# A decoder layer on one core: inputs laid out features first, values centred on GpSimd during self-attention

## The chip, the cores and the metric

The kernel runs on one core of one Trainium2 chip. The metric is the device time in microseconds, the median of three timed runs. Beside the timed runs one execution was recorded by the profiler; it is longer than the timed ones, and its durations are the ones that are read below. The engines are PE (TensorE, with PEld for its weight loads), DVE (VectorE), ACT (ScalarE), POOL (GpSimd) and SP (SyncE, which here issues DMAs only). Each executes its own list of instructions in order and waits for the others by semaphores.

## The reference, cut to what matters

The layer has 64 sequences of 64 tokens of 128 features: `x`, and a context `ctx` of the same shape. It is a post-norm decoder layer of three parts.

```python
x = layernorm(x + attn(x))          # 8 heads, d_qk 64, d_v 16, relative-position bias conv[h, clip(j-i)]
x = layernorm(x + mlstm(x, ctx, ctx))
x = layernorm(x + shared(x) + sum_over_top2(gate * expert(x)))     # 1 shared, 8 routed experts

# mlstm (q = x, k = v = ctx), 4 heads of 32 features
gin = concat([q, k, v]);  ig = gin @ w_igate.T + b_igate;  fg = gin @ w_fgate.T + b_fgate
D   = exp(log_D - max(log_D))       # log_D: cumulated log_sigmoid(fg) plus ig, lower triangle
C   = (q k^T / sqrt(32)) * D;  h = C / max(|sum C|, exp(-max log_D)) @ v
out = (h - mean(h)) / sqrt(var(h) + eps) * (1 + ln_weight)        # per head
```

As the head's mean of `h` is taken off at the end, the kernel takes the mean of each head's 32 features off `v` beforehand: these are the centred values.

## The kernel before, in words

The 4096 tokens are 32 tiles of 128 (two sequences each), in eight groups `g` of four tiles (512 tokens). `tok` (called `tkr` in the trace) holds token rows: 128 partitions, 32 tiles, rows of 130 floats of which 128 are the features.

Stage A is self-attention, one group after the other. For group `g`: SP loads the token rows (`load_x`, L316; each load from the third on waits for the one two before it or earlier by the count of `ld_tok`). PE turns the four tiles to features first, four transposes into bank 7 (`x_turn`, L1069). ACT copies the bank to `xT` or `x1T` (`x_evac`, L682) and makes the rounded high part (`x_hi`, L678); POOL makes the low part (`x_lo`, L463), and adds the output bias to the token rows (`bias_in`, L469). Then come eight heads of projections (`z_mm`, L1079 to 1081, three matmuls of 512 columns for each half), which are evacuated (`z_evac`, L686) for scores (L1102), softmax on DVE (bias L1647, maximum L1650, subtraction L1651, and L1656, L1657 behind the values product), exponentials on ACT (L691), prob_turn (L1122), heads (L1132) and the output projection (`proj`, L1085), which DVE adds to the token rows.

The engines' lists interleave the groups by hand: while PE does the scores of group `g` it also does the `z_mm` of `g+1`, `x_turn(g+2)` stands ahead of `proj(g, 0)`, and ACT's `x_evac(g+2)` and `x_hi(g+2)` stand between the exponentials and the `probT` copies of group `g`. An instruction that waits thus holds all that stands behind it on its engine.

Stage B is the mLSTM cross-attention from about 151 us, group by group again, with the routing work of earlier groups between. SP loads a group's context rows (`context`, L353), PE turns them (`turn_ctx`, L1208), ACT copies them to `cT` (`turned_ctx`, L724), PE makes the gates from `xT` and `cT` (L1231, L1235), and the centred values are made by PE and ACT for groups 0, 5 and 7 (`centred`, L1222, a product with the matrix `cen`; `values`, L734) and by DVE for the others:

```python
bst(dve.tensor_reduce(vsum[:, :], c3, AX.X, ALU.add))                   # head_sums, L1960
stt(vals..., spread(vsum...), -1.0 / DH, c3, ALU.mult, ALU.add)         # values_d, L1964
```

After it come the shared FFN, routed experts in pairs of slots, and the last layernorm with the output in eight DMAs.

The small inputs are prepared on the chip: the bias rows by a detour through DRAM (`conv_pad`, read back as a Hankel form `hankel`, turned by a matmul with `flip`, L1257), the wide gate weights by three small transposes (L1250) and copies, and `cen` by POOL (L480 to 485). All of these, the token loads, the fillers `slots` (L339), the weights `sup`, `sdn` (256 KB each) and `wdn` (2 MB, L342), and the context are issued by SP into one queue; ACT's own queue carries `w_qk`, `w_v` and `w_out`.

Of the kernel before, what the change touches and what calls it, by code (L numbers as in the profile page):

```python
# [46 lines left out]
N_CONST, N_TABLES, N_MASK = 16, 26, 17  # L47
# [28 lines left out]
def decoder_layer(nc, x, ctx_in, w_qk, w_v, w_out, b_out, conv, w_ig, b_ig, w_fg, b_fg, ln_w,  # L76
                  sh_up, sh_down, ro_up, ro_down, router_w, out):
# [32 lines left out]
    bout = sb("bout", [P, D])  # L110
# [8 lines left out]
    cpad = sb("cpad", [H, P])  # L119
    cin = sb("cin", [H, 2 * MAXPOS + 1])  # L120
    bias = sb("bias", [P, H, S])
    gw = sb("gw", [2 * NH, 3 * D])
    gwT = sb("gwT", [P, 3, 2 * NH])
    HR = P // GT
    wg = [sb(f"wg{n}", [P, 2, HR]) for n in range(2)]
    bi = sb("bi", [P, 1])
    bf = sb("bf", [1, P])
    lnw = sb("lnw", [P, D])
    rw = sb("rw", [P, E])

    flip = sb("flip", [S, P])
# [28 lines left out]
    vals = [sb(f"vals{n}", [P, GT, NH, DH + 1]) for n in range(2)]  # L160
# [15 lines left out]
    cen = sb("cen", [P, P])  # L176
# [91 lines left out]
    al_ok = [sem(f"al_ok{k}") for k in range(GT)]  # L268

# [41 lines left out]
    def _(sp):  # L311
        def load_x(g):
            r = slice(g * GT, g * GT + GT)
            if g > 1:
                sp.wait_ge(s["ld_tok"], 16 * (g - 1))
            sp.dma_start(tok[:, r, :], x_tok[:, r, :]).then_inc(s["ld_tok1" if g == 1 else "ld_tok"], 16)  # L316
        load_x(0)
        sp.dma_start(cin[:, :], conv).then_inc(s["ld_conv"], 16)
        sp.wait_ge(s["cpad_ok"], 3)
        sp.dma_start(conv_pad, cpad[:, :]).then_inc(s["stored"], 16)  # L320
        load_x(1)
        sp.dma_start(gw[0:NH, :], w_ig).then_inc(s["ld_gw"], 16)
        sp.dma_start(gw[NH:2 * NH, :], w_fg).then_inc(s["ld_gw"], 16)
        sp.wait_ge(s["stored"], 16)
        sp.dma_start(hankel, bass.AP(tensor=conv_pad.tensor, offset=0, ap=[[1, S], [P, H], [1, S]])).then_inc(s["ld_hank"], 16)
        for dst, src in ((bi[:, :], bass.AP(tensor=b_ig.tensor, offset=0, ap=[[0, P // NH], [1, NH], [1, 1]])),
                         (bf[:, :], bass.AP(tensor=b_fg.tensor, offset=0, ap=[[0, 1], [0, P // NH], [1, NH]])),
                         (rw[:, :], router_w),
# [17 lines left out]
        def context(g):  # L346
            if g > 0:
                sp.wait_ge(s["cs_ok"], 16 * g)
            if g > 1:
                sp.wait_ge(s["cT_ps"], g - 1)  # L350
# [1876 lines left out]
```

## Time and profile before

| | |
|---|---|
| time, median of 3 runs | 446.7 us (446.43 to 446.93) |
| span of the profiled execution | 470.2 us (23.5 above the median; the page has no other time of this execution) |
| mean granted TensorE clock | 0.969 |
| PE, PEld busy | 437.5 (93%), 375.8 (80%) |
| DVE, ACT, POOL busy | 315.0 (67%), 295.0 (63%), 189.0 (40%) |

The span goes from the first to the last instruction of the profiled execution. A share of busy time is a mean over the three stages, whose limits differ; what a place is worth is read from the stretch that it stands in.

### The profile page before, as it was taken

What the parts mean: (1) busy time and instruction counts of PE and PEld (TensorE: products, weight loads), DVE (VectorE), ACT (ScalarE), POOL (GpSimd) and SP (SyncE); (2) the same over time, 40 slices, a digit from 0 to 9 for tenths busy, and PEclk for the clock granted to TensorE, in tenths of its full rate; (3) what the DMA queues carried; (4) which work ended last, traced back from release to release, by engine and by line L of the source; (5) the groups of instructions that cost most, each with busy time, mean ns of one, the idle gap of its engine ahead of it and who ended that gap; (6) DMA issues with size and microseconds to landing.
All of it is one profiled execution on the core that took longest, in us unless ns stands there. A gap on an engine that the chain in (4) does not pass through costs nothing.

```text
span 470.2 us, 14331 instructions
## 1 busy us (share of the span) xinstructions
PE 437.5 (93%) x5094; PEld 375.8 (80%) x5095; DVE 315.0 (67%) x999; ACT 295.0 (63%) x649; POOL 189.0 (40%) x220
## 2 busy tenths in 40 slices
PE   8999999999998999999989999989778999899994
PEld 7688888888877667766658999978767998799963
DVE  5678888888888789887864787455434434343974
ACT  5678777867675989877648853444344554136654
POOL 5622022016200122227575655456656555545430
PEclk9999999999999999979798999998999999989999
DMA  4352324900000052111121252112212222224536
GB/s 124 93 148 57 101 54 114 238 25 2 3 25 1 26 185 89 47 44 46 58 64 58 64 130 70 52 45 77 70 56 72 76 68 75 77 58 158 194 100 197
DMA packets 47774, 38.11 MB, mean 81 GB/s; under 512 B 5104, under 2 KB 40944, under 8 KB 47712
## 3 DMA queue, kind: packets, MB, share of 16 engines
q1 hardware_dynamic: 42672, 27.64, 21.5%
q0 software_dynamic: 4320, 8.92, 5.6%
q8 instruction: 40, 0.66, 0.6%
q10 hardware_dynamic: 720, 0.72, 0.5%
q14 instruction: 22, 0.18, 0.1%
HBM read 19.30 MB, written 16.34 MB: 76 GB/s over the span
## 4 chain that ended last, share of the span: by engine, by line
PE 66%; DVE 15%; ACT 6%; issue 6%; another core or an unknown queue 5%; DVEq 1%; DMA 1%; ACTq 0%
PE bank L1419 6%; PE bank L1506 6%; PE bank L1464 5%; PE bank L1474 5%; PE bank L1292 3%; PE bank L1314 3%; PE bank L1295 3%; DVE negmax L1650 2%; DVE prob L1647 2%; PE bank L1132 2%; PE bank L1079 2%; PE bank L1122 2%; PE bank L1081 2%; PE bank L1080 2%
## 5 line engine op out<-in xcount | busy, mean ns | idle before, releaser
L658 POOL DMA_INDIRECT routed<-rh,zbuf x71 | 71.7, 1010 | 66.1 <-DVE rh L2085 41.3
L2085 DVE TENSOR_SCALAR rh<-bank,zbuf 128x128 f32<-128x128 f32 x71 | 24.7, 348 | 55.9 <-remote 23.9
L1506 PE MATMUL bank<-wdn,prob 128*128 x384 | 50.9, 283 | 9.6 <-DVE rh L2085 7.7
L1506 PEld LDWEIGHTS bank<-wdn,prob 128*128 128x128 f32 x384 | 46.4, 194 | 12.7 <-issue 9.0
L996 ACT ACTIVATE prob<-bank 128x512 f32<-128x512 f32 x48 | 27.6, 597 | 33.1 <-PE bank L1495 15.9
L554 POOL DMA_INDIRECT slots<-zbuf,slot x32 | 31.4, 982 | 23.7 <-PE bank L1419 9.1
L554 POOL DMA_INDIRECT slots<-tkr,slot x32 | 31.5, 984 | 14.9 <-issue 7.2
L1493 PE MATMUL bank<-xT_hi,wq_hi 128*128 128x256 f32 x96 | 30.0, 313 | 1.5 <-issue 1.0
L981 ACT ACTIVATE prob<-bank 128x512 f32<-128x512 f32 x23 | 13.6, 597 | 27.1 <-PE bank L1464 26.4
L1419 PEld LDWEIGHTS bank<-sdn,qblk 128*128 128x128 f32 x256 | 29.7, 192 | 0.5
L1419 PE MATMUL bank<-sdn,qblk 128*128 128x128 f32 x256 | 29.9, 275 | 0.0
L691 ACT ACTIVATE prob<-prob 128x512 f32<-128x512 f32 x32 | 20.2, 631 | 14.9 <-DVE prob L1651 14.8
L1495 PE MATMUL bank<-xT_lo,wq_hi 128*128 128x256 f32 x96 | 28.0, 292 | 0.4 <-issue 0.4
L2091 DVE TENSOR_TENSOR wq_lo<-wup,wq_hi 128x512 fp32r<-128x512 f32 x24 | 16.6, 693 | 17.5 <-ACT wq_hi L987 10.5
L1494 PE MATMUL bank<-xT_hi,wq_lo 128*128 128x256 f32 x96 | 27.8, 290 | 0.3 <-issue 0.3
L1079 PE MATMUL bank<-xT_hi,wq_hi 128*128 128x512 f32 x64 | 27.9, 435 | 0.0
L1474 PE MATMUL bank<-wdn,prob 128*128 x184 | 25.4, 282 | 2.3 <-ACT prob L981 2.1
L1314 PEld LDWEIGHTS bank<-vals,cmat 64*64 64x64 f32 x512 | 18.1, 139 | 9.9 <-issue 9.9
L1474 PEld LDWEIGHTS bank<-wdn,prob 128*128 128x128 f32 x184 | 23.2, 198 | 2.6 <-issue 2.6
L1081 PE MATMUL bank<-xT_lo,wq_hi 128*128 128x512 f32 x64 | 25.2, 394 | 0.0
L1080 PE MATMUL bank<-xT_hi,wq_lo 128*128 128x512 f32 x64 | 25.0, 390 | 0.0
L1651 DVE TENSOR_TENSOR prob<-prob,negmax 128x512 f32<-128x512 f32 x32 | 23.3, 729 | 1.1
(348 smaller groups left out, 1202.9 us busy)
## 6 DMA issues: line engine op xcount, KB each, us to landing
slots<-x2T SPq DMA_DIRECT2D x8, 585.0 KB, 5.4
zbuf<-slots SPq DMA_DIRECT2D x24, 130.0 KB
tkr<-in_x SPq DMA_DIRECT2D x8, 256.0 KB, 2.9
cs<-in_ctx SPq DMA_DIRECT2D x8, 256.0 KB, 2.8
wup<-in_L_ffn_routed_up SPq DMA_DIRECT2D x1, 2048.0 KB, 9.4
zbuf<-tkr SPq DMA_DIRECT2D x8, 256.0 KB
out_x<-x2T SPq DMA_DIRECT2D x8, 256.0 KB
tkr<-routed SPq DMA_DIRECT2D x6, 256.0 KB
```

What stands on the lines that cost most here:

```text
L554: pool.indirect_dma_start(slots, bass.IndirectOffsetOnAxis(ap=slot[:, k, t:t + 1], axis=0), (tkr, tk1)[k][:, t, :], None).then_inc(scat[g ...
L658: pool.indirect_dma_start(routed, bass.IndirectOffsetOnAxis(ap=xr[n][:, :].bitcast(I32)[:, DEST:DEST + 1], axis=0), yr[n % 4][:, :], None) ...
L1079: mm(bank[4 + h % 2][:, :], wq_hi[:, h, :], xh[:, :], start=True, stop=False)
L1080: mm(bank[4 + h % 2][:, :], wq_lo[:, h, :], xh[:, :], start=False, stop=False)
L1081: mm(bank[4 + h % 2][:, :], wq_hi[:, h, :], xl[:, :], start=False, stop=True).then_inc(s["z_ps"], 1)
L1314: m = mm(bank[5 + k // 2][r, c:c + 33], cmat[r, k % 2, h * S:(h + 1) * S], vals[q][r, k, h, :], start=True, stop=True)
L1419: m = mm(bank[4 + g % 2][:, k * D:(k + 1) * D], shT[g % 2][:, c, k * P:(k + 1) * P], sdn[:, c, :], start=(c == 0), stop=(c == FC - 1))
L1474: m = mm(bank[6 + n % 2][:, 0:D], hT[:, n % 2, c * P:(c + 1) * P], wdn[:, bass.ds(e * (FC * D) + c * D, D)], start=(c == 0), stop=(c == FC ...
L1493: mm(u, wst_hi[q][:, k], xp_hi[q], start=True, stop=False)
L1494: mm(u, wst_lo[q][:, k], xp_hi[q], start=False, stop=False)
L1495: m = mm(u, wst_hi[q][:, k], xp_lo[q], start=False, stop=True)
L1506: m = mm(bank[6 + a][:, 0:D], hTp[:, q, c // 2, c % 2, a, :], wdn[:, bass.ds(e * (FC * D) + c * D, D)], start=(c == 0), stop=(c == FC - 1))
```

## The change

The host hands over the inputs in other layouts, and what made these layouts on the chip is gone. `xT` and `ctxT` are the token and context rows features first (128 x 4096), loaded by group into `xT`/`x1T` and `cT0`/`cT1`. `bias` is the finished rows of the relative-position bias. `pack` (128 x 585 floats) holds the wide gate weights, the forget bias, `ln_weight`, the output bias, the input bias and the router. `x`, `ctx` and the result are laid out by partition, tile, feature, so that a group is a run of 2 KB per partition on the DRAM side. The centred values of all eight groups are made by POOL within stage A, by seven operations of which each waits for the one before, and stand in `total_in` (the last group in `last_vals`).

```diff
-N_CONST, N_TABLES, N_MASK = 16, 26, 17
+N_CONST, N_TABLES, N_MASK = 4, 14, 17
...
+        def load_xT(g):
+            if g > 1:
+                sp.wait_ge(s["v_ps"], g - 1)
+                sp.wait_ge(s["xlo_ok"], g - 1)
+            sp.dma_start(xTp[g % 2][:, :], xT_in[:, g * W:(g + 1) * W]).then_inc(ld_xT[g % 2], 16)
...
+        def context(g):
+            if g > 1:
+                sp.wait_ge(s["vals_ok"], g - 1)
+            sp.dma_start(cs[g % 2][:, :, :], ctx_tok[:, g * GT:g * GT + GT, :]).then_inc(ld_cs[g % 2], 16)
+
+        def context_T(g):
+            if g > 1:
+                sp.wait_ge(s["dd_ps"], GT * (g - 1))
+            sp.dma_start(cT[g % 2][:, :], ctxT_in[:, g * W:(g + 1) * W]).then_inc(ld_cT[g % 2], 16)
...
+        def centre(g):
+            c3 = cs[g % 2][:, :, :].rearrange("p k (h d) -> p (k h) d", h=NH)
+            pool.wait_ge(ld_cs[g % 2], 16 * (g // 2 + 1))
+            n = DH // 2
+            cst(pool.tensor_tensor(half[:, :, 0:n], c3[:, :, 0:n], c3[:, :, n:2 * n], ALU.add))
+            while n > 1:
+                n //= 2
+                cst(pool.tensor_tensor(half[:, :, 0:n], half[:, :, 0:n], half[:, :, n:2 * n], ALU.add))
+            cst(pool.tensor_scalar(half[:, :, 0], half[:, :, 0], -1.0 / DH, None, ALU.mult))
+            pool.tensor_tensor(vals[g][:, :, 0:DH], c3, spread(half[:, :, 0], [P, GT * NH, DH]), ALU.add).then_inc(s["vals_ok"], 1)
...
+        for g in range(2):
+            centre(g)
+        for g in range(2, NG):
+            x_lo(g, g % 2)
+            bias_in(g)
+            centre(g)
...
-            if turn:
-                x_evac(g + 2, q)
-                x_hi(g + 2, q)
-            if front:
-                values(0)
+            if not isinstance(loads, int) or loads > 0:
+                x_hi(g + 2, q, loads)
...
-            if g + 2 < NG:
-                x_turn(g + 2)
-            if last:
-                centred(0)
             proj(g, 0)
...
-        warm(6)
-        x_turn(0)
-        warm(4)
+        warm(6)
...
-            if second:
-                turn_ctx(g + 2)
...
-            if g > 0 and g + 1 in BY_DVE:
-                head_sums(g + 1)
...
-            if g + 1 in BY_DVE:
-                values_d(g + 1)
```

SP's list at the start, before: the token loads (`tkr`) with the small inputs between, and the fillers `slots` (shown in the trace as from `x2T`) behind them.

```order
L316 DMA tkr<-in_x 128x4x128
L318 DMA cin<-in_L_attn_conv 8x21
L320 DMA conv_pad<-cpad 8x128 [waits cpad_ok]
L316 DMA tkr<-in_x 128x4x128
L322 DMA gw<-in_L_xattn_w_igate 4x384
```

The second half of that stretch, before: the other token loads, the fillers, the weights and the first context load.

```order
L316 DMA tkr<-in_x 128x4x128 [waits ld_tok] x6
L339 DMA slots<-x2T 128x9x130 [waits pre_ok]
L339 DMA slots<-x2T 128x9x130 [waits pr_ps] x7
L340 DMA sup<-in_L_ffn_shared_up 128x512
L341 DMA sdn<-in_L_ffn_shared_down 128x4x128
L342 DMA wdn<-in_L_ffn_routed_down 128x32x128
L353 DMA cs<-in_ctx 128x4x128
```

SP's list now, from its first DMA to the second filler:

```order
L311 DMA xT<-in_xT 128x512
L311 DMA x1T<-in_xT 128x512
L314 DMA bias<-in_bias 128x512
L315 DMA pack<-in_pack 128x585
L305 DMA tkr<-in_x 128x4x128 x2
L305 DMA tkr<-in_x 128x4x128 [waits ld_tok] x6
L324 DMA cs<-in_ctx 128x512 x2
L329 DMA cT<-in_ctxT 128x512 x2
L311 DMA xT<-in_xT 128x512 [waits xlo_ok,v_ps,pre_ok]
L341 DMA slots<-x2T 128x9x130
L341 DMA slots<-x2T 128x9x130 [waits pr_ps]
```

SP's list now around `wdn` (`xT` is group 6, `x1T` group 7, `cs` the groups 5, 6 and 7):

```order
L324 DMA cs<-in_ctx 128x512 [waits vals_ok]
L344 DMA sup<-in_L_ffn_shared_up 128x512
L345 DMA sdn<-in_L_ffn_shared_down 128x4x128
L346 DMA wdn<-in_L_ffn_routed_down 128x32x128
L311 DMA xT<-in_xT 128x512 [waits xlo_ok,v_ps]
L311 DMA x1T<-in_xT 128x512 [waits xlo_ok,v_ps]
L324 DMA cs<-in_ctx 128x512 [waits vals_ok] x2
```

The token loads moved behind four other loads, the first two context groups and both `cT` stand ahead of `xT(2)`, and the last two `xT` loads (groups 6 and 7) stand behind `wdn`; the context, which followed `wdn`, is drawn into stage A.

POOL's list in stage A, before: behind the constants only `xT_lo` and the bias of each group (a loop of two).

```order
L504 MEMSET qblk 128x2048
L506 UNCONDITIONAL_BRANCH
L506 ISA
L461 ISA [waits xhi_ok]
L463 TENSOR_TENSOR xT_lo<-xT,xT_hi 128x512 [waits xT_ok,z_ps]
L469 ISA [waits xT_ps,ld_attn]
L469 TENSOR_TENSOR tkr<-tkr,bout 128x4x128
```

POOL's list now, from the second centring to the third: `half` are the partial sums, `total_in` receives the values.

```order
L479 TENSOR_TENSOR half<-cs 128x256 [waits ld_cs1,vals_ok]
L482 TENSOR_TENSOR half<-half 128x16x8 [waits csteps]
L482 TENSOR_TENSOR half<-half 128x16x4 [waits csteps]
L482 TENSOR_TENSOR half<-half 128x16x2 [waits csteps]
L482 TENSOR_TENSOR half<-half 128x16 [waits csteps]
L483 TENSOR_SCALAR half<-half 128x16 [waits csteps]
L484 TENSOR_TENSOR total_in<-cs,half 128x16x32 [waits csteps]
L461 TENSOR_TENSOR xT_lo<-xT,xT_hi 128x512 [waits z_ps,xhi_ok,vals_ok]
L470 TENSOR_TENSOR tkr<-tkr,pack 128x4x128 [waits ld_tok,ld_pack]
L479 TENSOR_TENSOR half<-cs 128x256 [waits ld_cs0]
```

Two whole centrings, which wait for `cs(0)` and `cs(1)`, now stand ahead of the `xT_lo` of group 2, and one behind the bias of every later group.

PE's list at the first output projection, before (`xT_hi1`, `xT_lo1` are the parts of group 1):

```order
L1081 MATMUL bank5<-xT_lo1,wq_hi 128x512
L1069 MATMUL bank7<-ident,tkr 128x128 x4
L1085 MATMUL bank2<-wo,oT 128x128
L1132 MATMUL bank3<-vblk,probT 64x34 x8
L1102 MATMUL pair<-zbuf 64x64 x16
```

The same place now:

```order
L1051 MATMUL bank5<-xT_lo1,wq_hi 128x512
L1055 MATMUL bank2<-wo,oT 128x128
L1103 MATMUL bank3<-vblk,probT 64x34 x8
L1072 MATMUL pair<-zbuf 64x64 x16
L1093 MATMUL bank6<-ident,prob 128x128 x4
```

The four transposes between the projection of `z` and `proj` are gone, in each of the first six groups; nothing stands in their place.

## Rows read from the trace of the kernel before

**Rows 1.** The page: busy time by engine; chain's shares by engine.
```profile
PE 437.5 (93%) x5094; PEld 375.8 (80%) x5095; DVE 315.0 (67%) x999; ACT 295.0 (63%) x649; POOL 189.0 (40%) x220
...
PE 66%; DVE 15%; ACT 6%; issue 6%; another core or an unknown queue 5%; DVEq 1%; DMA 1%; ACTq 0%
```
**Rows 2.** Windows: length; busy PE, PEld, DVE, ACT, POOL; clock, DMA share, GB/s.
```profile
60.00:100.00 40.00, 39.45 (x697) 33.67 (x699) 34.24 (x90) 29.78 (x63) 7.31 (x6) 1.00 0.50 126
165.00:200.00 35.00, 33.89 (x504) 24.70 (x501) 31.80 (x108) 31.06 (x89) 8.86 (x9) 1.00 0.33 108
202.20:209.00 6.80, 6.80 (x51) 4.00 (x53) 6.04 (x26) 5.25 (x18) 1.27 (x1) 0.50 0.13 39
```
**Rows 3.** Timeline, PE, start: begin, length, form, [idle before <- releaser].
```profile
4.99 1.11 PE L1069 MATMUL bank<-ident,tkr 128*128 128x128 f32 x4 [0.47 <-DMA tkr<-in_x]
...
16.34 0.69 PE L1102 MATMUL pair<-zbuf 64*64 64x64 f32 x32 [0.78 <-ACT zbuf L686]
...
32.89 0.47 PE L1079 MATMUL bank<-xT_hi,wq_hi 128*128 128x512 f32 x1
```
**Rows 4.** Timeline, SP's issues (length: from the first issue to the last's end).
```profile
13.47 6.08 SPq L316 DMA_DIRECT2D tkr<-in_x  x3
...
81.52 13.16 SPq L353 DMA_DIRECT2D cs<-in_ctx  x2
...
159.82 0.39 SPq L353 DMA_DIRECT2D cs<-in_ctx  x1
```
**Rows 5.** Groups of POOL: count, busy us, mean ns, idle before.
```profile
L469 POOL TENSOR_TENSOR tkr<-tkr,bout 128x512 f32 (+1 forms) x8 | 9.5, 1191 | 0.1
...
L463 POOL TENSOR_TENSOR xT_lo<-xT,xT_hi 128x512 fp32r<-128x512 f32 x3 | 3.9, 1288 | 35.4 <-ACT xT_hi L678 35.4
L485 POOL TENSOR_TENSOR cen<-cen,ident 128x128 f32<-128x128 f32 x1 | 0.5, 453 | 0.1
```
**Rows 6.** Timeline, ACT, three places.
```profile
27.64 0.64 ACT L678 ACTIVATE xT_hi<-xT 128x512 fp32r<-128x512 f32 x1
...
91.51 0.58 ACT L682 ACTIVATE xT<-bank 128x512 f32<-128x512 f32 x1
...
152.07 0.58 ACT L724 ACTIVATE cT<-pair 128x512 f32<-128x512 f32 x1
152.55 0.59 ACT L720 ACTIVATE x1T<-pair 128x512 f32<-128x512 f32 x1
```
**Rows 7.** Timeline, PE, stages A and B.
```profile
73.84 0.60 PE L1069 MATMUL bank<-ident,tkr 128*128 128x128 f32 x4
74.27 0.39 PE L1085 MATMUL bank<-wo,oT 128*128 128x128 f32 x2
...
158.42 0.66 PE L1208 MATMUL pair<-ident,cs 128*128 128x128 f32 x4
158.91 0.60 PE L1216 MATMUL pair<-ident,tkr 128*128 128x128 f32 x4
...
162.17 0.48 PE L1231 MATMUL bank<-one_row,bf 1*128 1x128 f32 x2
```
**Rows 8.** Timeline, DVE, stage A.
```profile
29.27 0.69 DVE L1650 TENSOR_REDUCE negmax<-prob 128x8 f32<-128x512 f32 x1
29.99 1.51 DVE L1651 TENSOR_TENSOR prob<-prob,negmax 128x512 f32<-128x512 f32 x1
...
75.30 0.21 DVE L1656 RECIPROCAL rden<-bank 128x8 f32<-128x8 f32 x1 [0.50 <-PE bank L1132]
```
**Rows 9.** Timeline, POOL, beside the second of rows 8.
```profile
29.77 1.19 POOL L469 TENSOR_TENSOR tkr<-tkr,bout 128x512 f32 x1
```
**Rows 10.** Groups of DVE: count, busy us, mean ns, idle before.
```profile
L1651 DVE TENSOR_TENSOR prob<-prob,negmax 128x512 f32<-128x512 f32 x32 | 23.3, 729 | 1.1
...
L1964 DVE SCALAR_TENSOR_TENSOR vals<-vsum,cs 128x512 f32<-128x512 f32 x5 | 3.4, 684 | 0.0
```
**Rows 11.** Waits of SP's own queue: us in total, times, longest.
```profile
SPq L353 <- DMA cs<-in_ctx: 4.3, 1, 4.3
```

More of the change, by code:

```diff
@@ L153, in decoder_layer @@
     cs = [sb(f"cs{n}", [P, GT, D]) for n in range(2)]
-    vsum = sb("vsum", [P, GT * NH])
+    half = sb("half", [P, GT * NH, DH // 2])
     x1T = sb("x1T", [P, W])
-    hankel = probT[0:S, :].rearrange("p (h s) -> p h s", h=H)
     xTp = [xT, x1T]
@@ L268, in decoder_layer @@
     al_ok = [sem(f"al_ok{k}") for k in range(GT)]
+    ld_cs = [sem(f"ld_cs{n}") for n in range(2)]
+    ld_cT = [sem(f"ld_cT{n}") for n in range(2)]
+    ld_xT = [sem(f"ld_xT{n}") for n in range(2)]
     def g4(t):
@@ L343, in _ @@
                      ro_down.rearrange("e (c p) h -> p e c h", p=P)).then_inc(s["ld_wdn"], 16)
[L346 to L350, printed above, removed]
-            if g - 2 in BY_DVE:
-                sp.wait_ge(s["vald_ok"], BY_DVE.index(g - 2) + 1)
-            sp.dma_start(cs[g % 2][:, :, :], ctx_tok[:, g * GT:g * GT + GT, :]).then_inc(s["cs_ok"], 16)
+        for g in range(FILL_TILES // DUMP // 2 + 2, NG):
+            load_xT(g)
+        for g in range(FILL_TILES // DUMP // 2 + 2, NG):
+            context(g)
         def second_copy(g):
@@ L365, in keys @@
                 sp.dma_start(al[g % 2][r, k, :, :].rearrange("p a s -> p (a s)"), arow[r, :]).then_inc(al_ok[k], 16)
-        for g in range(3):
-            context(g)
-        for g in range(2):
-            keys(g + 1)
-            context(g + 3)
+        keys(1)
+        context_T(2)
+        keys(2)
+        context_T(3)
         sp.wait_ge(s["iota_ok"], 1)
@@ L753, in maxima, with group_a @@
                                scale=row[:, NH + h:NH + h + 1], bias=row[:, h:h + 1]).then_inc(s["rh_ok"], 1)
-        def group_a(g, q, more, turn=True, first=False, front=False):
+        def group_a(g, q, more, loads=0, first=False, front=False):
             if not first:
@@ L817, in _ @@
         wq_high(0)
-        act.wait_ge(s["xT_ps"], 1)
-        act.activation(xT_hi[0][:, :], bank[7][:, :], ACT.Copy).then_inc(s["xhi_ok"], 1)
-        act.wait_ge(s["xlo_ok"], 1)
-        x_evac(0, 0)
-        act.wait_ge(s["ld_attn"], 16 * 4)
+        x_hi(0, 0, 1)
+        act.wait_ge(s["ld_attn"], 16 * 3)
         wq_high(1)
@@ L1246, in _ @@
             z_mm(0, h)
-            if h == 1:
-                pe.wait_ge(s["ld_gw"], 32)
-                for c in range(3):
-                    m = pe.transpose(bank[6][:, 8 * c:8 * c + 8], gw[:, c * D:(c + 1) * D], ident[0:8, 0:8])
-                m.then_inc(s["prep_ps"], 1)
-            if h == 3:
-                x_turn(1)
-            if h == 5:
-                pe.wait_ge(s["const_p"], 4)
-                pe.wait_ge(s["ld_hank"], 16)
-                mm(bank[2][:, :], flip[:, :], hankel.rearrange("p h s -> p (h s)"), start=True, stop=True).then_inc(s["prep_ps"], 1)
         pe.wait_ge(s["const_v"], 1)
-        pe.wait_ge(s["bias_ok"], 1)
         for g in range(NG):
@@ L1607, in _ @@
         dve.wait_ge(s["xhi_ok"], 1)
-        tt(xT_lo[0][:, :], bank[7][:, :], xT_hi[0][:, :], ALU.subtract).then_inc(s["xlo_ok"], 1)
+        tt(xT_lo[0][:, :], xTp[0][:, :], xT_hi[0][:, :], ALU.subtract).then_inc(s["xlo_ok"], 1)
         wq_low(1)
-        for q in range(2):
-            st(dve.memset(vals[q][:, :, :, DH:DH + 1], 1.0))
         st(dve.memset(keep_s[:, :, :], 1.0))
```

244 lines of the change are left out of this document (84 added, 160 removed).

## The prediction

> **What bounds the kernel now.** I read the page's busy times and chain first, then windows of one stage each, then the timelines around the edited places, last the waits of SP. The reader is to see that no single engine bounds the span: PE is busy 93% and PE has 66% of the chain, but DVE has 15% and ACT 6% [rows 1]. By stage: within self-attention PE is busy 39.45 of 40.00 us with DVE at 34.24 and ACT at 29.78, and POOL only 7.31, at a full granted clock; in cross-attention PE has 33.89 of 35.00, but DVE 31.80 and ACT 31.06, so three engines are nearly full there and taking work off one leaves the two others [rows 2]. POOL is the engine with room in self-attention, DMA moves at half its share there. The change takes work from the full engines and gives it to POOL and to SP's queue. So the question is whether what arrives by that queue and from POOL arrives in time; both execute strictly in order.
>
> **The change part by part.** All sums are made against the profiled execution, whose span is 470.2 us; the median of the timed runs is 23.5 below it. The page puts 5% of the chain (some 23 us) down to another core or an unknown queue [rows 1]; I do not know whether that is what the timed runs lack, it is far from the edited places, and I carry differences over to the median one for one.
>
> *1. The start, up to the projections of group 2.* Gains: the first transposes, 1.11, stood on the path behind the first load, which PE waited for until 4.99 [rows 3]; the bank copy on ACT behind them is 0.58 [rows 6], a second transposition 0.43 (as in step 2). Together about 2.1 earlier at the first scores (16.34 before [rows 3]). They hold only if group 2 is served as much earlier, and it isn't by the lists. The first token load is now fifth in SP's queue behind `xT`, `x1T`, `bias`, `pack`. From the window with DMA share 0.33 and 108 GB/s [rows 2] the engines together move 108/0.33 = 327 GB/s, 0.80 us for 256 KB. The first load of the queue lands by 4.95 as now [rows 3]; 1.07 MB more (256, 256, 300 and 256 KB) are 3.3 us, so `x(0)` lands at 8.2, or at 8.9 if the weights of ACT's queue share the engines. Then six token loads, each issued when the one before has landed: three issues in 6.08 us, the last of 0.37, that is 2.86 us per link [rows 4]. So `x(7)` is issued five links later, at 22.5 to 23.2, lands at 25.4 to 26.1, and `cs(0)`, `cs(1)`, two `cT` and `xT(2)` stand behind it in the queue at 0.80 each: `cs(0)` at 26.2 to 26.9, `xT(2)` at 29.4 to 30.1. Two waits follow. ACT made `xT_hi` of group 2 at 27.64 [rows 6]; it now waits up to 2.5 longer with what is queued behind it on ACT, the copies of `probT` that PE's heads wait for. POOL waits for `cs(0)` and does two centrings ahead of `xT_lo(2)`. A centring: POOL's 512 columns take 1191 ns and 128 columns 453 ns [rows 5], so 1.92 ns a column and 0.21; 256, 128, 64, 32, 16 columns are 0.70, 0.45, 0.33, 0.27, 0.24, the scale 0.24, the last sum 1.19, 3.4 in all, 3.6 with the six waits between them. Then 26.2 to 26.9 plus 7.2 plus 1.29 for `xT_lo` gives 34.7 to 35.4, against `z_mm(2,0)` at 32.89 [rows 3]. So +1.8 to +2.5; I take +2.1. Bounds: -2.1 if everything arrives in time, +2.9 with ACT's wait paid on top of the rest.
>
> *2. `x_turn` off PE.* From 73.84 to `proj` at 74.27 is 0.43 [rows 7]; the heads behind it are what DVE waited 0.50 for [rows 8]. The groups 2 to 5 of the list feel it where no load replaces the wait; I count four: -1.7 (0 to -2.6 for six). Behind it DVE is next, with 5.8 us of room in 40 [rows 2].
>
> *3. Centring beside the softmax.* While POOL added the bias at 29.77 for 1.19 us [rows 9], DVE's subtraction `prob<-prob,negmax` took 1.51 at 29.99 [rows 8], where its mean is 729 ns and a lone one 0.69 [rows 10]: 0.82 more. The reduction at 29.27 took its 0.69 beside POOL's `xT_lo` [rows 8]. POOL's reading operations now run 3.4 us longer per group, and a subtraction comes about every 4 us, so nearly each of six centrings meets one: a third of the time in the 1.19 operation (0.6 on the mean), a fifth in the 0.70 one (0.35), else in short ones (0.15 or less): about 0.3 each, +1.8. Bounds 0 (DVE has the room to hide it) and 6 times 0.82, +4.9.
>
> The Trainium skill, "SBUF — State Buffer", section "Who interferes with whom", says that a VectorE instruction with both inputs in SBUF contends with a GpSimd instruction that reads SBUF, the later one blocking until the first has ended, and that `tensor_reduce` never does; rows 8 and 9 agree in both points. By it the worst meeting costs a whole 1.19 and six of them 7.1, an estimate, which would make the sum +8.6.
>
> *4. `xT(6)` behind 2 MB.* SP's list has `sup`, `sdn` and `wdn`, then `xT(6)`. Before, `cs(0)` was issued in the very same place, at 81.52; SP's next issue waited for its landing 4.3 us [rows 11] and was out at 94.68 [rows 4], so the load behind `wdn` landed at about 94.3. ACT was ready for group 6 at 91.51 [rows 6]. It now waits 2.8 for the load and is spared 0.58 of the bank's copy. As the evacuations of group 5's projections stand behind it on ACT, PE stops too. I take +2.7; bounds 0 and +3.3.
>
> *5. Cross-attention.* At its entry ACT's two copies in a row lose the first: 152.07 to 152.55 [rows 6], 0.48. PE's turn of the context, 158.42 to 158.91, is 0.49 per group [rows 7], and five groups lose 0.68 twice on DVE [rows 10]. If all of it counted: 0.48, six groups at 0.49 and the two DVE-bound ones (4 and 6) at 1.36, -6.1. Against it stands a new chain: `cT(2)` is issued behind the keys of group 1, where the load of rows was issued at 159.82 [rows 4]; with a landing of 2.86 as for the token loads it is there at 162.7, and the gates, which were at 162.17 [rows 7], wait for it. The margin is about nothing, and an earlier PE turns into that wait. I take the entry, one turn and 0.6 of DVE's: -1.6. Bounds -6.1 and +1 (if the landing is half a us late in two groups).
>
> *6. The rest.* Finished bias and gate rows, two KB runs of the output, a constant table less: the work that hides the preparation is the evacuation of the first group's heads, the output is the last of the span. Below half a us to either side; nothing in the sum.
>
> Sum: 2.1 - 1.7 + 1.8 + 2.7 - 1.6 = +3.3, 473.5 against the profiled span, 450.0 against the median.
>
> **The rivals.**
> A. *The loads come in time.* Queue order delays nothing, as transfers of one queue are spread over all DMA engines and the 2 KB runs move faster. Then step 1 is -2.1 and step 4 is 0: -2.1 - 1.7 + 1.8 - 1.6 = -3.6, 443.1. For it: the DMA share is 0.50 in self-attention [rows 2]. Against it: the 4.3 that SP waited in the same place [rows 11].
> B. *Only the start is late.* `xT(6)` slips in ahead of the end of `wdn`: +3.3 - 2.7 = +0.6, 447.3. For it: its 256 KB are a ninth of what is ahead, and `cs(0)` in that place had nobody waiting but SP, so the landing is read indirectly. Against: the same 4.3 [rows 11].
> C. *POOL blocks the softmax in full.* Every centring costs DVE the measured 0.82: 3.3 + 3.1 = +6.4, 453.1. It decides once DVE's loss exceeds the 5.8 us of room in 40, that is about 0.9 a group. For it: rows 8 and 9. Against: most operations of a centring are short.
> D. *The clock falls.* PE's new waits in steps 1 and 4 are followed by a stretch at half clock (1.2 instead of 2.4 GHz), as at 202.20 to 209.00 [rows 2], where 6.80 us at 0.50 did what 3.4 would have: 450.0 + 3.4 = 453.4. Against it: in self-attention the clock is 1.00 and the expected stops are under 3 us.
> The Trainium skill, "TensorE: Matmul & The Clock Gate", section "HAM oscillation — how this bites in real kernels", describes waits on DMAs that throw TensorE back to its slow level in a loop; no row here shows a wait on a DMA doing so.
> E. *Cross-attention gains in full*, -6.1 instead of -1.6: 3.3 - 4.5 = -1.2, 445.5. For it: all three engines there lose work at once [rows 2]. Against it: the chain through `cT`.
>
> **How the numbers follow.** Forecast 0.37 (448.2 to 451.8 by steps 1 and 4), A 0.18, B 0.15, C 0.12, D 0.10, E 0.08. A difference under 0.2%, 0.9 us, cannot be told from none here: 445.8 to 447.6. Faster: A, half of E and a quarter of B, 0.27. Same: most of B and rests of E and of the forecast, 0.14. Slower: 0.59. The range leaves out half of A below and half of C and D above, about 0.2: 443.5 to 453.5.
>
> **What would show it.** In the profile after: PE waits for POOL's `xT_lo` or ACT's `xT_hi` at 33 to 36 us (step 1); no gap between projection and `proj` (2); subtractions on DVE above 1 us beside POOL's sums (3); ACT waits for a DMA of `xT` near 92 to 95 us (4); PE or ACT waits for `cT`'s DMA at the gates (5). The prediction is wrong if `xT(2)` and `xT(6)` are in place before ACT asks for them, or if the gates never wait and the groups of cross-attention shorten by more than half a us each.

## The result and the profile after

The changed kernel takes 465.48 us (463.35 to 466.44, 4 runs) against 446.56 for the kernel before: ratio 1.0422, 95% interval 1.0392 to 1.0453. That is 18.9 us slower, where 3.3 was forecast, outside the range of 443.5 to 453.5. The side was right; the size was not. Of a few kernels some executions lasted over 1.5% longer than the fastest; ratios and intervals leave these out.

The profiled execution of the changed kernel spans 463.4 us, 1.7 below its own time of 465.1. In the comparison runs the kernel before also spans about 2 us less than its time, so the 470.2 of its profiled execution was some 26 too long for a timed run. I therefore place the loss by the stages ahead of that disturbance. Cross-attention's first `floor` row stands at 153.03 before and at 170.00 after, its last at 232.27 and 249.85. Self-attention and the start lost 17.0, cross-attention 0.6 (79.24 to 79.85), and the remaining 1.3 belongs to what follows. How the last two share the rest is uncertain: the profiled execution of the kernel before had a stretch at half clock in cross-attention [rows 2], and a run below whose cross-attention is the kernel before's takes 76.62 there. By that run cross-attention lost 3.2 and what follows nothing.

The page after (busy time by engine; the chain by engine and by line), answering to [rows 1]:

```profile
PE 421.3 (91%) x4993; PEld 361.6 (78%) x4994; DVE 315.8 (68%) x978; ACT 288.9 (62%) x630; POOL 216.1 (47%) x266
...
PE 49%; DVE 21%; DMA 9%; issue 9%; ACT 6%; POOL 3%; SPq 1%; DVEq 1%; ACTq 0%; POOLq 0%
PE bank L1346 6%; DMA tkr<-in_x 5%; PE bank L1391 4%; PE bank L1401 4%; PE bank L1433 4%; DVE tkr L1551 3%; PE bank L1103 2%; POOL routed L669 2%; PE bank L1093 2%; PE bank L1227 2%; DVE prob L1557 2%; DVE negmax L1560 2%; PE pair L1072 2%; DMA routed<-rh,zbuf 2%; PE bank L1049 1%
```

PE, PEld and ACT do less, as the change says, and POOL does 27 us more. Two entries stand in the chain that nobody would look for in a kernel bound by PE: the token loads with 5%, and `tkr L1551` with 3%, the four rows in which DVE writes a group's layernorm. DVE's own busy time didn't fall, though its head sums and values (3.4 us each) are gone. Something on DVE got longer.

**The start.** The chain of waits of the kernel after, at the start (begin, length, what):

```profile
2.68 6.56 DMA tkr<-in_x
9.25 2.85 DMA tkr<-in_x
...
21.41 2.91 DMA tkr<-in_x
...
26.80 6.14 DMA xT<-in_xT
...
33.50 0.58 ACT probT L702
...
36.02 1.07 PE pair L1072 x32
...
40.25 0.43 PE bank L1049
```

The token loads come one after the other, then the load of `xT(2)` takes 6.14 from its issue. ACT, in order, holds the copies of `probT` behind it, so PE stands for 5.19. The first projection of group 2 begins at 39.90 (the chain takes it up at 40.25) instead of 32.89 [rows 3]. PE's timeline, at the end of the stop and at the first use of `xT_lo(2)`:

```profile
34.30 0.72 PE L1055 MATMUL bank<-wo,oT 128*128 128x128 f32 x2 [5.19 <-ACT oT L706]
...
40.90 0.55 PE L1051 MATMUL bank<-xT_lo,wq_hi 128*128 128x512 f32 x1
```

POOL's timeline of the same stretch (columns as in [rows 9], and in brackets the idle time before and its releaser):

```profile
29.49 0.95 POOL L479 TENSOR_TENSOR half<-cs 128x256 f32<-128x256 f32 x1 [8.31 <-DMA cs<-in_ctx]
...
33.60 0.73 POOL L479 TENSOR_TENSOR half<-cs 128x256 f32<-128x256 f32 x1
34.41 1.48 POOL L482 TENSOR_TENSOR half<-half 128x128 f32<-128x128 f32 x4
35.98 0.28 POOL L483 TENSOR_SCALAR half<-half 128x16 f32<-128x16 f32 x1
36.34 1.07 POOL L484 TENSOR_TENSOR total_in<-cs,half 128x512 f32<-128x512 f32 x1
37.49 1.29 POOL L461 TENSOR_TENSOR xT_lo<-xT,xT_hi 128x512 fp32r<-128x512 f32 x1
```

A centring takes 3.8 (33.60 to 37.41) where I had worked out 3.6, and the two stand ahead of `xT_lo(2)` as expected, but they begin at 29.49. PE didn't wait for them: `xT_lo(2)` is done at 38.78, 2.1 before its first use, and PE has no idle time between 34.30 and that use. At the pace of the kernel before (29.76 to 33.43) PE would have come there at about 38.0 and waited 0.8, an estimate.

**The groups.** The beginning of the layernorm's four rows marks each group of self-attention:

| group | 0 | 1 | 2 | 3 | 4 | 5 | 6 |
|---|---|---|---|---|---|---|---|
| before | 43.47 | 59.61 | 75.75 | 91.89 | 108.02 | 124.27 | 140.53 |
| after | 50.77 | 68.95 | 87.19 | 106.84 | 123.53 | 141.53 | 157.79 |
| lost since the group before | 7.30 | 2.04 | 2.10 | 3.51 | 0.56 | 1.75 | 0.00 |

Apart from the start, four steps lose about 2 us each, one of them 1.5 more. The cause stands in two timelines. DVE and then POOL before, at group 1:

```profile
59.61 1.11 DVE L1641 TENSOR_SCALAR tkr<-res,mv,rstd 128x128 f32 x4
```

```profile
60.71 1.29 POOL L463 TENSOR_TENSOR xT_lo<-xT,xT_hi 128x512 fp32r<-128x512 f32 x1 [13.84 <-ACT xT_hi L678]
61.95 1.19 POOL L469 TENSOR_TENSOR tkr<-tkr,bout 128x512 f32 x1
```

DVE and then POOL after, at group 1:

```profile
68.95 3.06 DVE L1551 TENSOR_SCALAR tkr<-res,mv,rstd 128x128 f32 x4
```

```profile
69.47 1.30 POOL L461 TENSOR_TENSOR xT_lo<-xT,xT_hi 128x512 fp32r<-128x512 f32 x1 [6.57 <-issue]
70.74 1.18 POOL L470 TENSOR_TENSOR tkr<-tkr,pack 128x512 f32<-128x512 f32 x1
```

Before, `xT_lo` began as the four rows ended. After, it begins 0.5 into them, and the last two rows take 1.40 and 1.23 instead of 0.34, one waiting for `xT_lo`, the next for the bias. So the four rows span 3.06 instead of 1.11, and 1.95 is lost on DVE, which PE waits for right behind. No centring runs there. What brought `xT_lo` forward is on ACT: `x_evac`, 0.58 of it ahead of `x_hi` [rows 6], is gone. `x_hi` stood 0.23 behind the first row before (59.84) and stands 0.22 ahead of it after (68.73). The four rows are long in the groups 0, 1, 2 and 4; in group 3 `xT(6)` was late and `xT_lo` fell behind the rows by chance.

**The clock.** Windows of the kernel after (columns as in [rows 2]):

```profile
34.41:41.24 6.83, 6.83 (x90) 6.10 (x91) 4.09 (x8) 2.20 (x5) 5.03 (x8) 0.50 0.72 153
92.43:95.84 3.41, 3.41 (x67) 3.17 (x59) 2.81 (x9) 0.91 (x2) 0.00 (x0) 0.50 1.06 162
```

TensorE had half its clock (1.2 instead of 2.4 GHz) in two stretches of self-attention, in which the kernel before had 1.00 throughout. The first follows the start's stop of PE, 5.2 on ACT's `oT`: from `proj` at 34.30 to the projection at 39.90 it took 5.60, against 3.13 before (29.76 to 32.89). The second follows stops of 1.29 and 0.61 behind the long rows; the 3.51 of group 3 holds 1.56 beyond the 1.95, about what 3.41 at half clock would cost.

### The profile page after: what moved, and what is told of

It reads as the page before. It is cut to its first block, busy times and chain, and to the rows that moved or that the text cites. A ratio compares the mean times of both kernels' runs of the same rounds, so it can differ in the third digit from the quotient of the medians.

```text
span 463.4 us, 14092 instructions
## 1 busy us (share of the span) xinstructions
PE 421.3 (91%) x4993; PEld 361.6 (78%) x4994; DVE 315.8 (68%) x978; ACT 288.9 (62%) x630; POOL 216.1 (47%) x266
## 4 chain that ended last, share of the span: by engine, by line
PE 49%; DVE 21%; DMA 9%; issue 9%; ACT 6%; POOL 3%; SPq 1%; DVEq 1%; ACTq 0%; POOLq 0%
PE bank L1346 6%; DMA tkr<-in_x 5%; PE bank L1391 4%; PE bank L1401 4%; PE bank L1433 4%; DVE tkr L1551 3%; PE bank L1103 2%; POOL routed L669 2%; PE bank L1093 2%; PE bank L1227 2%; DVE prob L1557 2%; DVE negmax L1560 2%; PE pair L1072 2%; DMA routed<-rh,zbuf 2%; PE bank L1049 1%
## 5 line engine op out<-in xcount | busy, mean ns | idle before, releaser
L669 POOL DMA_INDIRECT routed<-rh,zbuf x71 | 70.2, 989 | 45.2 <-DVE rh L1979 28.7
L1433 PE MATMUL bank<-wdn,prob 128*128 x384 | 48.0, 276 | 0.8 <-DVE rh L1979 0.7
L1433 PEld LDWEIGHTS bank<-wdn,prob 128*128 128x128 f32 x384 | 45.2, 192 | 1.7 <-DVE rh L1979 1.6
L979 ACT ACTIVATE prob<-bank 128x512 f32<-128x512 f32 x48 | 28.6, 598 | 14.7 <-PE bank L1422 11.9
L1049 PE MATMUL bank<-xT_hi,wq_hi 128*128 128x512 f32 x64 | 29.0, 453 | 2.7 <-DVE xT_lo L1529 2.6
L964 ACT ACTIVATE prob<-bank 128x512 f32<-128x512 f32 x23 | 13.7, 598 | 22.5 <-PE bank L1391 22.5
L1985 DVE TENSOR_TENSOR wq_lo<-wup,wq_hi 128x512 fp32r<-128x512 f32 x24 | 16.8, 699 | 16.1 <-ACT wq_hi L970 10.4
L1551 DVE TENSOR_SCALAR tkr<-res,mv,rstd 128x128 f32<-128x128 f32 (+1 forms) x64 | 25.7, 470 | 1.7 <-ACT rstd L713 1.7
L1557 DVE TENSOR_TENSOR prob<-pair,bias 128x512 f32<-128x512 f32 x32 | 22.0, 689 | 7.0 <-PE pair L1072 5.3
L1103 PE MATMUL bank<-vblk,probT 128*64 128x34 f32 x512 | 21.5, 229 | 5.4 <-DVE res L1574 5.2
L1103 PEld LDWEIGHTS bank<-vblk,probT 128*64 128x64 f32 x512 | 18.0, 140 | 10.0 <-issue 6.1
```

Of the source, the lines that this page charges most:

```text
L669: pool.indirect_dma_start(routed, bass.IndirectOffsetOnAxis(ap=xr[n][:, :].bitcast(I32)[:, DEST:DEST + 1], axis=0), yr[n % 4][:, :], None) ...
L979: act.activation(prob[:, 2 * q + b, :], up_bank(q, b)[:, :], ACT.Gelu).then_inc(s["hT_ok"], 1)
L1049: mm(bank[4 + h % 2][:, :], wq_hi[:, h, :], xh[:, :], start=True, stop=False)
L1103: m = mm(bank[2 + k % 2][a * S:(a + 1) * S, j * 34:j * 34 + 34], probT[:, j * P + a * S:j * P + a * S + S], vblk[:, k * 8 + a * 4 + j, :, ...
L1433: m = mm(bank[6 + a][:, 0:D], hTp[:, q, c // 2, c % 2, a, :], wdn[:, bass.ds(e * (FC * D) + c * D, D)], start=(c == 0), stop=(c == FC - 1))
L1551: tsc(dst[:, k, :], src[:, k, :], mv[:, k, 0:1], rstd[:, k:k + 1], ALU.subtract, ALU.mult).then_inc(done, 1)
```

## The experiments

Theory after the traces: the start loses 7.3 to late loads and two centrings, four groups lose 1.95 each because POOL's `xT_lo` and bias now meet DVE's layernorm rows, and the clock falls behind these stops. Rivals: the centrings themselves, by the subtractions they run beside (step 3 of the prediction); the load behind `wdn`; the missing transposes.

### xT_lo behind the layernorm's rows

```diff
+            if g >= 3:
+                pool.wait_ge(s["x1_ok"], GT * (g - 2))
             pool.tensor_tensor(xT_lo[q][:, :], xTp[q][:, :], xT_hi[q][:, :], ALU.subtract)
```

> The changed kernel with one wait more: POOL makes xT_lo of group 3 and later, and the bias behind it, only when DVE has written the layernorm rows (tkr) of the group three before. Theory (the layernorm's tensor_scalar and POOL's xT_lo and bias hold each other up, 1.95 us in four groups): all rows of tkr take 0.34 again, the groups come down from 18.2 to about 16.2 us, and the time falls by 7 to 9, to about 457. Rival (the centrings are what costs, by the subtraction beside them): no more than 1 us changes, 464 to 466, as the centrings are all still there.

Measured: 460.95 (459.55 to 463.86), ratio 1.0357 (1.0304 to 1.0409). The groups 1 to 3 come in 16.12, 16.06 and 16.20, and the rows are back at 0.34 each. Timelines of DVE, then POOL, at group 1:

```profile
65.43 1.11 DVE L1553 TENSOR_SCALAR tkr<-res,mv,rstd 128x128 f32 x4
```

```profile
66.70 1.30 POOL L463 TENSOR_TENSOR xT_lo<-xT,xT_hi 128x512 fp32r<-128x512 f32 x1 [4.56 <-DVE tkr L1553]
```

With all centrings in place the groups are as short as before, so the rival falls. But the time fell by 4.5, not 7 to 9, and by 2.9 if the ratios are compared, whose intervals overlap. The next group took 18.29, as ACT now waited 3.6 for `xT(6)`: an earlier ACT meets the same landing. And 143 to 157 ran at half clock.

### The same clash put into the kernel before

```diff
-        with pool.Fori(1, NG // 2) as i:
-            for n in range(2):
-                x_lo(2 * i + n, n)
-                bias_in(2 * i + n)
+        for g in range(2, NG):
+            pool.wait_ge(s["o_ok"], GT * (g - 2) + 2)
+            bias_in(g)
+            x_lo(g, g % 2)
```

> The kernel before, in which POOL adds the bias of group g not behind xT_lo but ahead of it, released by the instruction of DVE that stands just ahead of the layernorm's rows. Nothing else of the change is in it. Theory: in five groups the rows of tkr meet the 1.19 us of POOL, 1.0 to 1.2 us each: 446.6 becomes 451.5 to 453. Rival (the slow groups come from the removed transposes, the loads or the centrings): within 0.5 us of 446.6.

Measured: 457.52 (457.21 to 457.87), ratio 1.0266 (1.0236 to 1.0295): 12 us slower, more than the theory asked. DVE, then POOL:

```profile
61.31 2.97 DVE L1641 TENSOR_SCALAR tkr<-res,mv,rstd 128x128 f32 x4
```

```profile
61.47 1.22 POOL L469 TENSOR_TENSOR tkr<-tkr,bout 128x512 f32<-128x512 f32 x1 [15.55 <-DVE o L1657]
62.66 1.28 POOL L463 TENSOR_TENSOR xT_lo<-xT,xT_hi 128x512 fp32r<-128x512 f32 x1
```

I had counted the bias alone; `xT_lo` followed at once and met the rows too, 1.9 in each of four groups and 2.2 in a fifth, 9.6 in all. Two of those groups took 19.2 and 19.3 instead of 18.0, with a stretch of 3.41 at half clock in each. Self-attention ends at 164.69 instead of 153.03, which is nearly the whole 12. Without one transpose removed or centring added, the order of two POOL instructions against DVE's rows costs that much by itself.

### A copy more on ACT

```diff
             if not isinstance(g, int) or g >= 2:
                 act.wait_ge(s["z_ps"], H * (g - 1))
+                act.activation(xT_hi[q][:, :], xTp[q][:, :], ACT.Copy).then_inc(s["act_again"], 1)
+                act.wait_ge(s["act_again"], g - 1)
             act.activation(xT_hi[q][:, :], xTp[q][:, :], ACT.Copy).then_inc(s["xhi_ok"], 1)
```

> The changed kernel in which ACT makes xT_hi of groups 2 to 7 twice, 0.63 us of added work in each, so that POOL's xT_lo starts 0.63 later, as it did when ACT still copied the bank. Theory (it is the 0.6 that the removed copy took which moved xT_lo onto the layernorm's rows): xT_lo starts as the last of the four rows ends, most of the 1.95 per group goes, and a kernel with more work is 4 to 8 faster than the changed one: 457 to 461. Rival (any lateness of xT_hi costs): 3 to 4 slower, 469.

Measured: 457.81 to 467.0, ratio 1.0295 (1.0198 to 1.0392) from three of the five executions. As a time this is unclear: two executions, 466.26 and 467.0, are no faster than the changed kernel, and the profiled one is the latter. The trace answers the question all the same. With 0.63 us of useless work per group `xT_lo` starts at 52.63 for rows at 51.43, every row takes 0.34, and the groups 1 to 3 take 16.12, 16.05 and 16.07. So the removed copy had kept the two apart. The profiled execution had 10.24, 3.41 and 13.65 at half clock within self-attention; that this is where it lost the gain again is likely and not shown.

### wdn behind xT(7)

```diff
-        sp.dma_start(wdn[:, :].rearrange("p (e c h) -> p e c h", e=E, c=FC),
-                     ro_down.rearrange("e (c p) h -> p e c h", p=P)).then_inc(s["ld_wdn"], 16)
         for g in range(FILL_TILES // DUMP // 2 + 2, NG):
             load_xT(g)
+        sp.dma_start(wdn[:, :].rearrange("p (e c h) -> p e c h", e=E, c=FC),
+                     ro_down.rearrange("e (c p) h -> p e c h", p=P)).then_inc(s["ld_wdn"], 16)
         for g in range(FILL_TILES // DUMP // 2 + 2, NG):
             context(g)
```

> The changed kernel with the 2 MB of wdn issued behind the loads of xT(6) and xT(7). Theory: ACT's wait of 1.27 for xT(6) goes, and with it at most the 1.5 us of the same group at half clock: 1 to 3 us less, 462.5 to 464.5. But then xT_lo of group 6 may come beside the layernorm as in the other groups, which costs 1.95 again: no change within the spread. Rival (the load behind wdn is the main loss): 5 us less or more.

Measured: 464.93 (462.95 to 468.3), ratio 1.0457 (1.0407 to 1.0506), no change. As allowed for, the group whose `xT_lo` had been late met the rows now (3.03). And the wait only moved: POOL's timeline shows it ahead of the next centring, at 126.09, with `xT_lo(7)` behind that.

```profile
126.09 0.73 POOL L479 TENSOR_TENSOR half<-cs 128x256 f32<-128x256 f32 x1 [17.88 <-DMA cs<-in_ctx]
...
130.29 1.27 POOL L461 TENSOR_TENSOR xT_lo<-x1T,xT_hi 128x512 fp32r<-128x512 f32 x1
```

### The first two centrings behind xT_lo(2)

```diff
-        for g in range(2):
-            centre(g)
         for g in range(2, NG):
             x_lo(g, g % 2)
             bias_in(g)
+            if g == 2:
+                centre(0)
+                centre(1)
             centre(g)
```

> The changed kernel with the centrings of groups 0 and 1 behind xT_lo and the bias of group 2 instead of ahead of them. Theory (at the start two things are late in a row, the load of xT(2) at 32.9 and then two centrings of 3.9 each on POOL): xT_lo(2) starts at about 33.6 instead of 37.5 and the time falls by 3 to 4, to about 462. Rival (only the load is late, the centrings are hidden behind it): below 1 us.

Inconclusive as a time (458.65 to 469.03). In the trace `xT_lo(2)` starts at 33.34 as expected, but the rows of group 0 at 49.33, only 1.4 earlier. Even that is not the centrings' doing: in the run with `xT_lo` behind the layernorm's rows, where both centrings still stand ahead, the rows of group 0 come at 49.31. In both runs the half clock behind PE's stop lasted 3.41 instead of 6.83. So the rival holds: the load of `xT(2)`, for which ACT waits until 32.57, sets the start, and the centrings are hidden behind it.

### xT(2) early as well

```diff
         for g in range(2, NG):
             load_x(g)
+            if g == 5:
+                load_xT(2)
```

> The changed kernel with the load of xT(2) issued behind x(5) instead of behind x(7), cs(0), cs(1) and both cT, and with the centrings of groups 0 and 1 behind xT_lo and the bias of group 2. Theory (the start is lost to two waits in a row): the layernorm of group 0, at 50.77 in the changed kernel and 43.47 before, comes to 42 to 44, and the time falls by 6 to 8, to about 458, with the clashes still there. Rival (token loads and centrings are only in the way by chance, and something else is late next): less than 3.

Measured: 460.94 (456.26 to 461.99), ratio 1.0358 (1.0281 to 1.0435). The rows of group 0 come at 44.23, so 6.5 of the start's 7.3 are back. The early load was needed for it, as moving the centrings alone gave nothing; whether it would have been enough with the centrings still ahead, no run shows. The clashes are still there (3.05 in three groups). The median fell by 4.5 only, and by 2.9 if the ratios are compared. Why not by 6.5 is open: the mean granted clock of these runs, 0.962, was that of the changed kernel's (0.961).

### All four edits

> All four edits on the changed kernel: xT_lo behind the layernorm's rows, wdn behind xT(7), xT(2) early, the first two centrings behind xT_lo(2). Theory: the losses add up, 7 at the start, 8 at the rows, 2 to 3 at wdn and its half clock: 465.5 becomes 446 to 449, and stage A ends at 152 to 154 as in the kernel before. If it is below 444.5, cross-attention has kept some of its own gain after all. Rival (the centrings cost at the subtraction): stage A remains 4 or more longer than before, 451 or more.

Measured: 449.36 (447.78 to 452.24, without one of 458.96), ratio 1.0084 (1.0046 to 1.0122). The losses add up: 15 of the 18.9 are back by the ratios. Self-attention ends at 155.78. The first group took 17.45, as a centring met the first of group 0's rows (1.22), and another took 19.48: with `wdn` ahead of `cs(6)` and the centring of group 6 ahead of `xT_lo(7)`, that starts at 114.07 for an `xT_hi` of 107.50.

### wdn behind the context, centrings one group later

```diff
         for g in range(2, NG):
             x_lo(g, g % 2)
             bias_in(g)
             if g == 2:
                 centre(0)
-                centre(1)
-            centre(g)
+            centre(g - 1)
+        centre(NG - 1)
```

> As the run with all four edits, but wdn stands behind cs(6) and cs(7) too, and each later centring stands behind the xT_lo and bias of the next group, so that none meets the layernorm's rows. Theory (there wdn merely moved its delay on to cs(6), for which POOL waited ahead of xT_lo(7), 3.2 us, and a centring met the rows of group 0, 0.9): stage A ends 3 to 4 earlier, near 152, all rows of tkr take 0.34, and the time is 445 to 446.5, the same as the kernel before. Rival (the centrings beside the subtractions cost in themselves): 448 or more.

Measured: 450.06 (449.41 to 453.26), ratio 1.0119 (1.0083 to 1.0155); the theory missed. No row of the layernorm was met, yet the first four groups take 16.5 to 16.7 instead of 16.1. DVE, then POOL:

```profile
47.53 1.28 DVE L1566 TENSOR_TENSOR prob<-prob,negmax 128x512 f32<-128x512 f32 x1
```

```profile
47.53 0.73 POOL L483 TENSOR_TENSOR half<-cs 128x256 f32<-128x256 f32 x1
```

Here the centring follows the bias at once and meets the subtraction, 1.28 instead of 0.69. This is step 3 of the prediction at last, at 0.5 to 0.6 a group: in this order it is real. In the changed kernel all 32 subtractions together took 23.9 against 23.3 before [rows 10], so there it was worth 0.5 in the whole.

### The same, with the centrings back at the landing of their rows

> The run with all four edits with one thing different: wdn is issued behind cs(6) and cs(7) too; the centrings stay where that run had them, at the landing of their context rows, and not behind the next group's xT_lo as in the last but one. Theory (the 3.2 us that POOL's xT_lo(7) waited for cs(6) go, and the subtractions are not met as often, which cost 0.5 to 0.6 a group there): groups of 16.1 us, stage A ends at 152 to 153, time 445.5 to 447, within 0.5% of the kernel before. Rival (whichever order is taken, the centrings cost 3 us or more): 449 or more.

Measured: 449.63 (447.42 to 450.77), ratio 1.0094 (1.0066 to 1.0123). The groups are at 16.05 to 16.5 and self-attention ends at 152.34, earlier than before (153.03): everything that the change had cost there is back. The time isn't; 4 to 5 us stay. So the theory was right on the stage and wrong on the total. In the profiled execution what remains lies in cross-attention. Windows from the first to the last `floor` row of this run, and of the kernel before with the clash alone, whose cross-attention is unchanged:

```profile
152.34:233.66 81.32, 75.27 (x1024) 52.15 (x1022) 61.09 (x208) 62.23 (x180) 25.76 (x26) 0.90 0.23 73
```

```profile
164.69:241.31 76.62, 74.68 (x1064) 53.84 (x1060) 65.46 (x216) 65.30 (x189) 25.38 (x26) 0.97 0.24 74
```

This execution is 4.7 longer there, at a mean clock of 0.90 against 0.97. The run with the later centrings, whose self-attention is 4.9 longer, took 77.13 there at 0.93: what this order gave back was lost again behind it. Over all executions the mean granted clock is 0.978, against 0.992 for the kernel before.

### PE work that serves nothing

On the run with the later centrings (once) and on the last run (once and twice more):

```diff
-            for k in range(GT):
-                m = pe.transpose(x_bank(g)[:, k * P:(k + 1) * P], tok[:, g * GT + k, :], ident[:, :])
+            for k in range(2 * GT):
+                m = pe.transpose(x_bank(g)[:, k % GT * P:(k % GT + 1) * P], tok[:, g * GT + k % GT, :], ident[:, :])
```

> The run before this one, with PE turning the four token tiles of each cross-attention group twice: the work that turning the context took there before the change is back on PE (0.49 in each of seven groups, 3.4 us), and serves nothing. Theory (in cross-attention the end is set by a ring of waits through ACT and DVE, so PE work taken off only turned into waiting): at most 1 us slower. Rival (PE sets the pace there): 3 to 4 slower.

> The run before this one with PE turning each cross-attention group's token tiles twice (four more transposes in each of eight groups, 0.49 us each, that serve nothing). Theory (what still lies between that run and the kernel before is the clock: mean granted clock 0.978 against 0.991, as PE waits in cross-attention where the removed transposes had kept it at work): the mean clock rises to 0.985 or more and the time falls by 1 to 3, to 447 to 448.5. Rival (the useless work only adds its own time): 3 to 4 slower, 453; or, if PE is just not on the path, no change, 449.6.

> The same with the tiles turned three times, eight transposes more in each group than needed. Theory: the clock rises no less, the time is that of the run with four more or up to 1 us below it as long as PE has room (about 1 us a group), 446 to 448.5. Rival (added work shows): 4 to 7 slower than with none, 454 to 456.

Measured, with the mean clock of each run's executions:

| run | time | ratio (95%) | clock |
|---|---|---|---|
| later centrings, no added work | 450.06 | 1.0119 (1.0083 to 1.0155) | 0.978 |
| later centrings, four transposes a group | 448.51 | 1.0064 (1.0032 to 1.0095) | 0.987 |
| last order, no added work | 449.63 | 1.0094 (1.0066 to 1.0123) | 0.978 |
| last order, four a group | 447.43 | 1.0051 (1.0026 to 1.0075) | 0.984 |
| last order, eight a group | 448.39 | 1.0055 (1.0031 to 1.0079) | 0.987 |

The two runs with four are 1.5 and 2.2 faster than those without, and with eight the ratio is as with four. So the added work (an estimated 3.9 us of PE time for four a group, eight times the 0.49 of [rows 7]) shows no cost that the clock doesn't give back; PE is at most a small part of the path in cross-attention, and the clock goes up with its work. A window of the last order without and then with four more transposes:

```profile
200.00:215.00 15.00, 13.60 (x140) 9.03 (x138) 11.31 (x45) 9.93 (x31) 2.45 (x2) 0.67 0.18 55
```

```profile
200.00:215.00 15.00, 12.76 (x192) 9.66 (x188) 12.54 (x45) 11.67 (x34) 5.38 (x5) 1.00 0.18 56
```

In the same 15 us PE executed 192 matmuls, the added ones among them, instead of 140 at 1.00 instead of 0.67. The window was chosen where the two differ; ahead of their last microseconds the whole executions had 23.9 at half clock without and 10.2 with, and the stretch between the first and the last `floor` row took 81.32 and 76.06. The intervals of the ratios overlap, so the gain is likely rather than proven, and a rest of 1 to 2 us against the kernel before stays open. No version here is faster than the kernel before.

## Why the prediction was wrong, point by point

**Step 1, the start.** Right that group 2 would be served late; wrong in the path, and so in the size: +2.1 forecast, with +2.9 as the upper end; 7.3 measured, 6.5 of which came back with the two edits together. The sum let POOL's two centrings set the end, at 34.7 to 35.4, with ACT's wait for `xT(2)` hidden behind them. It was the other way round: PE stopped for 5.19 behind ACT's wait, and `xT_lo(2)` was ready before PE came to it. The token loads were nearly as read: the first landed at 9.25 (8.2 to 8.9 forecast), the last was issued at 24.33 (22.5 to 23.2) and took 3.3 to land. The failed term is the load behind them: I let the five loads follow that landing at 0.80 each, but `xT(2)` landed at 32.94, 6.14 after its issue, not at 29.4 to 30.1; that is about 1.06 each. And the half clock behind PE's stop, 2.5 up to the projection of group 2, had no term in the sum.

**Step 2, the transposes.** They are gone, but no -1.7 came: a group that meets none of the losses above takes 16.05 to 16.2, against 16.14 before. What was next in line had less room than the 5.8 in 40 suggested; that it was DVE, as the prediction said, no run shows by itself. ACT's removed copy, which I had priced as a gain, was the term that hurt.

**Step 3, POOL beside DVE.** This step and step 1 are the two that failed. Its place was right and its instruction wrong. I looked for the subtraction, which rows 8 and 9 show being met, and asked what the new POOL work would meet; I didn't ask what the old POOL work, `xT_lo` and the bias, would meet once ACT let it start earlier. The subtractions cost 0.5 in the whole; the layernorm's rows cost 1.95 in four groups, 7.8. So +1.8 was forecast for this step, and 8.3 measured. Rival C, the nearest, had the wrong pair as well, and its limit of 0.9 a group was a slip: 5.8 in 40 is 2.3 in a group of 16.14.

The Trainium skill, "SBUF — State Buffer", section "Who interferes with whom", names `tensor_scalar` among the operations that can take the shared pair by their two-port mode. The rows agree: 1.40 and 1.23 instead of 0.34. I had used that section's sentence on two inputs and passed over this one.

**Step 4, xT(6) behind wdn.** ACT did wait for it, 1.27 at 107.98 instead of the 2.8 worked out, as ACT itself was late by then; with the rows out of the way it waited 3.6, near the forecast. (The step's own terms, 2.8 less the 0.58 spared, make 2.2 and not the 2.7 that went into the sum.) Moving `wdn` aside alone changed the time by nothing that could be told. A wait's length is read against the moment at which the waiter arrives, and that moment had moved by 15 us.

**Step 5, cross-attention.** +0.6 against -1.6 forecast, or +3.2 against the run of 76.62. The chain through `cT` was not the reason: PE never waited there for that load. PE's, DVE's and ACT's busy time fell by 3.4, 6.0 and 3.4 us, and the stage is no shorter. Waits of DVE in cross-attention, before and then after (in total, times, longest):

```profile
DVE logf L1689 <- ACT flog L744: 1.8, 4, 0.8
DVE cmat L1752 <- ACT decay L862: 1.5, 3, 0.6
```

```profile
DVE logf L1599 <- ACT flog L741: 7.2, 5, 2.1
DVE cmat L1662 <- ACT decay L849: 5.9, 8, 1.2
```

As I read these rows, the work taken off became waiting in a ring that goes from DVE's normaliser to ACT's decays and gates and back. That the added transposes showed no cost speaks for PE having little part in it; no run cut the ring itself, so the reading is not shown.

**Rival D, the clock,** came true besides the forecast and not instead of it: two stretches in self-attention, worth about 2.5 at the start and 1.6 in the third group. That it is also the main part of the 4 to 5 us which no reordering gave back is likely: the clock is lower and rises with added work. No run holds everything but the clock fixed, so that stays open.

## What to carry to other kernels

When an instruction is removed, look at what it had kept apart: list what the engine behind it then starts earlier, and lay that over the other engine that shares a port with it. A timeline of both engines around the edit shows it, and the cure is one semaphore wait, which here gave back in the groups 1 to 3 what a removed copy had been giving for nothing. A load that is put behind others in one queue has to be timed against the moment its waiter arrives, and moving the big one aside only pays if everything behind it is moved ahead too. Where PE is off the path, useless work for it may be cheaper than the clock it loses by idling; here the gain was likely, at 1.5 to 2.2 us.

## What the runs showed of the hardware

Four rows of `tensor_scalar` on 128x128 floats took 0.34 each, and 1.22 to 1.42 while a POOL operation of 512 columns ran; a `tensor_tensor` of 512 columns with both inputs in SBUF took 0.69, and up to 1.54 beside POOL's bias. Stops of PE of 1.3 and 0.6 us close together (90.91 and 92.18) were followed by 3.41 at half clock, and a stop of 5.2 by 6.83; the prediction had held stops under 3 us against rival D. The first two centrings on POOL took 4.0 and 3.8, against the 3.6 worked out from two rows of other operations.
